# A byte-wide table of message bucket numbers, and one engine instead of two to evict the messages, in a two-stage graph network

**Trace summary.** The page is one execution under the profiler, slowest core; times in us unless marked ns, Lnnn a source line. Parts: engine busy times, 40 slices in busy tenths (PEclk is TensorE's granted clock), DMA queues, the critical chain, the costliest instruction groups (busy, mean ns, idle before and its releaser), DMA issues.

```text
span 4693.6 us, 107364 instructions
## 1 busy us (share of the span) xinstructions
PE 3614.0 (77%) x27568; PEld 2900.4 (62%) x27569; DVE 3208.5 (68%) x8264; ACT 1801.6 (38%) x4389; POOL 2402.4 (51%) x2369
## 2 busy tenths in 40 slices
PE   3589888988976666666668778788778778777876
PEld 1546655656645555555545777775777776777775
DVE  8958777777877777777765665665665665665666
ACT  0015554544521111111113334664333665333665
POOL 2877777777227777777740002772001774000775
PEclk9559888988987778787878999999999999999999
DMA  1111111111023222222331776773776764677676
GB/s 44 37 47 52 48 51 47 47 49 45 8 59 79 75 77 78 76 77 76 79 43 59 214 214 196 203 205 102 214 213 201 203 203 123 191 215 211 194 204 173
DMA packets 675286, 555.19 MB, mean 118 GB/s; under 512 B 160663, under 2 KB 586837, under 8 KB 675230
## 3 DMA queue, kind: packets, MB, share of 16 engines
q0 software_dynamic: 111712, 277.47, 20.8%
q1 hardware_dynamic: 563518, 277.07, 20.6%
HBM read 309.23 MB, written 245.08 MB: 118 GB/s over the span
## 4 chain that ended last, share of the span: by engine, by line
PE 31%; POOL 23%; issue 22%; DVE 19%; DVEq 3%; DMA 1%; ACT 1%; POOLq 0%; ACTq 0%; SPq 0%
PE ps L831 16%; POOL slot_rows L640 12%; PE ps L834 12%; POOL y_sb L651 11%; DVE mid L1631 5%; DVE mid L1647 5%; DVE a_code L1627 2%; DVE iota_h L1627 2%; DVEq L1647 1%; DMA y_sb<-in_x_dram,idx_st 1%; DVE mid L1560 1%; DVEq L402 1%; DVE y_sb L1292 1%; DVE y_sb L1262 0%; PE ps L922 0%
## 5 line engine op out<-in xcount | busy, mean ns | idle before, releaser
L663 POOL DMA_INDIRECT mid<-msgs,block_idx x750 | 724.1, 965 | 1521.9 <-DMA msgs<-mid 1265.1
L831 PE MATMUL ps<-mid 128*128 128x128 f32 (+3 forms) x7668 | 1153.0, 295 | 192.2 <-DVE mid L1647 187.5
L675 ACT ACTIVATE mid<-ps 100x50 f32<-100x50 f32 (+3 forms) x1869 | 760.7, 420 | 1107.2 <-PE ps L834 646.6
L831 PEld LDWEIGHTS ps<-mid 128*128 128x128 f32 (+3 forms) x7668 | 830.7, 175 | 366.3 <-issue 320.3
L651 POOL DMA_INDIRECT y_sb<-in_x_dram,idx_st x808 | 791.9, 980 | 419.3 <-issue 249.6
L640 POOL DMA_INDIRECT slot_rows<-y_sb,row_st x784 | 868.1, 1107 | 264.5 <-issue 237.2
L834 PE MATMUL ps<-y_sb,mid 128*128 x6552 | 786.8, 278 | 229.6 <-DVE mid L1631 222.8
L834 PEld LDWEIGHTS ps<-y_sb,mid 128*128 128x128 f32 x6552 | 748.6, 192 | 269.6 <-issue 269.5
L1647 DVE TENSOR_SCALAR mid<-iota,slot_lo,slot_w 128x128 f32<-128x128 f32 x2250 | 654.4, 365 | 347.2 <-PE ps L831 325.2
L834 PE MATMUL ps<-y_sb 128*128 128x193 f32 x1616 | 441.2, 429 | 267.0 <-DVE mid L1560 186.7
L834 PEld LDWEIGHTS ps<-mid 100*128 100x128 f32 (+2 forms) x1884 | 354.7, 210 | 387.3 <-ACT mid L675 211.3
(11 more groups left out here) (250 smaller groups left out, 3469.4 us busy)
## 6 DMA issues: line engine op xcount, KB each, us to landing
msgs<-mid SPq DMA_DIRECT2D x819, 256.0 KB, 2.6
y_sb<-slot_rows SPq DMA_DIRECT2D x101, 268.0 KB, 3.0
y_sb<-in_edge_attr_dram SPq DMA_DIRECT2D x54, 256.0 KB
y_sb<-in_x_dram,idx_st POOLq DMA_INDIRECT x808, 2.5
slot_rows<-y_sb,row_st POOLq DMA_INDIRECT x784
mid<-msgs,block_idx POOLq DMA_INDIRECT x750, 3.7
y_sb<-in_edge_attr_dram SPq DMA_DIRECT2D x44, 224.0 KB
mid<-codes SPq DMA_DIRECT2D x204, 8.0 KB
```

Of the source, the lines that this page charges most:

```text
L663: nc.gpsimd.indirect_dma_start(out=rows[:, s % RB, :], out_offset=None, in_=msg_blocks, in_offset=bass.IndirectOffsetOnAxis(ap=block_idx[: ...
L675: return nc.scalar.activation(o, i, func, **kw)
L831: return nc.tensor.matmul(o, a, b, start=False, stop=False, skip_group_check=True)
```

**Timings so far.**

| | before |
|---|---|
| time, median of 3 runs | 4693.31 us (4690.52 to 4697.14) |
| the profiled execution | 4695.39 us, span 4693.6 us, granted clock 0.892 |
| TensorE busy, weight loads | 3614.0 us (77%), 2900.4 us (62%) |
| VectorE busy | 3208.5 us (68%) |
| ScalarE busy | 1801.6 us (38%) |
| GpSimd busy | 2402.4 us (51%) |
| share of the chain that ended last | PE 31%, POOL 23%, "issue" 22%, DVE 19% |
| `L834` products of the messages, x6552 | 786.8 us busy, 229.6 us idle before |
| their weight loads, x6552 | 748.6 us busy, 269.6 us idle before (issue 269.5) |
| `L1638` VectorE copies of a bank | 693 ns each |

**Computes.**

```python
# block 0: sums of node and edge features over the incoming edges
msg  = (x @ W_lin + b_lin)[col] + (edge_attr @ W_edge + b_edge)
x    = layernorm(x + relu(segment_sum(msg, row)))
# block 1: three relational layers (8 edge types, mean over each type), relu between them
def rgcn_conv(x, src, dst, etype, W, root, bias):
    seg  = dst * 8 + etype
    sums = segment_sum(x[src], seg);  cnt = segment_sum(1, seg)
    h    = (sums / maximum(cnt, 1)).reshape(n, 8, -1)
    return einsum('nrf,rfo->no', h, W) + x @ root + bias
x    = layernorm(x + rgcn_conv(relu(rgcn_conv(relu(rgcn_conv(x, ...))))))
```

**Modification.** The table `tile_bucket` holds one byte for each tile instead of a 32-bit integer. ScalarE copies all four banks of a quad, and the two counters of copies become one. VectorE no longer copies banks, so its loop over groups makes picks alone and doesn't run three groups ahead of a copy any more.

```diff
-        tile_bucket = sb("tile_bucket", [1, 3, TA3], I32)
+        tile_bucket = sb("tile_bucket", [1, 3, TA3], U8)
...
                 def store_msgs(g, b, n):
-                    done = S["a_taken_act"] if b % 4 else S["a_taken_dve"]
-                    sp.wait_ge(done, taken(l, b % 4, 2 * n + b // 4 + 1))
+                    sp.wait_ge(S["a_taken"], g + (l * AG + 1))
...
-                def take_rest(g, b, n):
-                    if b:
-                        act.wait_ge(S["a_made"], g + (l * AG + 1))
-                        wait_used(act, stored[b], 16 * n + stored_before(l, b))
-                        copy(a_out[:, b, :], ps[:, 2 + b, :]).then_inc(S["a_taken_act"], 1)
-
-                in_turns(act, AG, take_rest, 4)
+                def take_msgs(g, b, n):
+                    act.wait_ge(S["a_made"], g + (l * AG + 1))
+                    wait_used(act, stored[b], 16 * n + stored_before(l, b))
+                    copy(a_out[:, b, :], ps[:, 2 + b, :]).then_inc(S["a_taken"], 1)
+
+                in_turns(act, AG, take_msgs, 4)
...
                         buckets[:] = values(bucket_of, g * BLK, many, NW * R - 1, BUCKET)
                     at = buckets[b * BLK:b * BLK + BLK]
                     pe.wait_ge(S["a_picked"], g + (l * AG + 1))
-                    wait_used(pe, S["a_taken_act"] if b else S["a_taken_dve"], taken(l, b, n))
+                    wait_used(pe, S["a_taken"], g + (l * AG - 3))
...
-                def take_first(g, b, n):
-                    if b % 4 == 0:
-                        dve.wait_ge(S["a_made"], g + (l * AG + 1))
-                        wait_used(dve, stored[b % 4], 16 * (2 * n + b // 4) + stored_before(l, b % 4))
-                        v.tensor_copy(a_out[:, b % 4, :], ps[:, 2 + b % 4, :]).then_inc(S["a_taken_dve"], 1)
-
-                in_turns_led(dve, AG, pick_slots, take_first, 8, 3)
+                in_turns(dve, AG, pick_slots, 8)
```

More of the change, by code:

```diff
@@ L361, in gnn_resnorm @@
                  "n_taken n_stat bn_step stat_begun sd_made rstd_made h_made h_made_act h_turned h_copied "
-                 "y_made y_taken_act y_taken_dve a_picked a_made a_taken_dve a_taken_act "
+                 "y_made y_taken_act y_taken_dve a_picked a_made a_taken "
                  "b_picked b_squared b_picked_act b_used neg_made out_made out_in")
@@ L389, in b_gathered_before @@
             return 16 * l * -(-(NS - b) // RB)
-        def taken(l, b, n):
-            return l * QUADS + n if b == 0 else l * (AG - QUADS) + 3 * (n - 1) + b
         def column(picks, c):
@@ L1104, in _ @@
                 in_turns(pe, AG, make_msgs, 4)
-                pe.wait_ge(S["a_taken_act"], (l + 1) * (AG - QUADS))
-                pe.wait_ge(S["a_taken_dve"], (l + 1) * QUADS)
+                pe.wait_ge(S["a_taken"], (l + 1) * AG)
                 for w in range(NW):
```

**Effect.** The kernel now needs 19.8% more time.

The changed kernel takes 5623.5 us (median of 4 runs, 5616.65 to 5625.33) against 4692.9 us before: a ratio of 1.198, with a 95% interval of 1.196 to 1.200, or 930.6 us more. The profiled execution has a span of 5623.3 us.

What follows compares the result with a forecast made beforehand. The prediction took TensorE to pace the message stages, with the bucket-number load ending each quad's wait. From 4693 us it took 165 us for shorter loads and added 15 us for later stores: 4543 us, within 4520 to 4702 us.

Steps and rivals of the forecast that it cites:

- What ends the wait: Message stage: the load of 16 bucket numbers (median 1.55 us), not VectorE's picks or copy, ends TensorE's idle 1.10 us a quad.
- 16 bytes would cost what four words cost, 0.74 us: Register load in each quad: cost grows with what is fetched, so it falls from 1.55 to 0.74 us.
- The way to the other side: Load priced by number of registers, plus unpacking each byte: 0.2 us more a quad, 4734 us; slower given 0.14.
- room was there: Message stage: ScalarE's four copies of 0.60 us fit the quad of some 4.1 us; VectorE is rid of 0.69 us.
- freeing VectorE alone was worth nothing: Message stage: taking the copy off VectorE gains nothing while the load ends last.
- the saved time off the quad: Message stages: each load falls by 0.81 us, leaving quads of some 4.1 us; 165 us over 204 quads.
- The 15 us set aside for slower stores: Message stages: 15 us given back for stores landing later, with DMA engines used some 85% instead of 71.1%.

**Why the prediction was wrong.**

**The main cause.** The sequencer's load of 16 bucket numbers takes 5.71 us (median) from a table of bytes and 1.55 us from a table of 32-bit words, and TensorE's next products wait for it. Putting the table alone to bytes in the kernel before took that from 4691.4 us to 5647.4 us; putting the table alone back to words in the changed kernel took that from 5623.5 us to 4659.9 us. Over the three layers the loads grew by 846.1 us, while the change lost 930.6 us.

**What ends the wait was read rightly.** The prediction said that TensorE's idle 1.10 us a quad (16 tiles, for which the sequencer loads the bucket numbers at once) was the register load and not the pick that the profile named. That held: in the changed kernel each quad's first product still starts some 0.35 us after the end of a load, only the load is 4.16 us longer, and the profile now calls the same gap "issue". The releaser that it printed before was the last semaphore event ahead of the gap; the load itself is no wait that the profile counts.

**The step that failed: 16 bytes would cost what four words cost, 0.74 us.** The rows behind it were a load of four words (0.74 us), one of six (0.93 us) and one of 16 (1.55 us). In all of them the number of values and the number of bytes grow together, so they can't say which of the two is paid for; the prediction chose bytes. The runs show that values are, and that a value narrower than a word is dearer: in the changed kernel the four values at the end of a layer took 1.47 us at the least and 16 took 5.71 us, by estimate (5.71 - 1.47) / 12 = about 0.35 us for each further one, where words took (1.55 - 0.74) / 12 = about 0.07 us. A table of 16-bit integers gave 5.70 us and 5622.2 us, the same as bytes. Narrowing the table thus saved nothing and made the load of 16 values 3.7 times as long. The Trainium skill, in "Runtime: NRT & Kernel Launch", section "Instruction fetch mechanics", gives about 200 ns a register for the runtime's loads of registers, which the page has coming from HBM, and says nothing of the element's width. Here the table lies in SBUF, the two estimates lie on either side of that figure, and the measured times decide.

**What the rows also held: the DMA traffic.** The prediction took 0.74 and 1.55 us as what the load itself costs. In each layer's first load, before any store runs, 16 words took 1.12 to 1.13 us, 16 bytes 3.80 to 3.81 us, and four words 0.34 to 0.36 us; beside the stores the medians were 1.55, 5.71 and 0.76 us. In a kernel that loaded the same words four times a quad, loads of 16 words took 1.10 us with every engine and the DMA engines idle, and 1.96 us (median) with the DMA engines at least 0.70 busy. No run left the stores out, so this rests on the traces alone; bytes are the dearer either way.

**The way to the other side was named, and priced 20 times too low.** The prediction's rival was a load that goes by the number of registers with work added for each byte, at 0.2 us a quad and 4734 us. It was the right kind of event, but its price was taken from nothing in the profile; by the medians of the load the measured one is 4.16 us a quad. With no row for a load of bytes, there was no bound on that side, and the range of 4520 to 4702 us was not supported.

**A term that was missing: the clock.** The sum had no term for the clock. While the sequencer halts for a load of bytes, TensorE runs out of work and stands idle for about 3 to 5 us in each quad, and in 196 of 204 quads it then runs part of the products at the lower of its two clock levels (1.2 GHz), with matmul records 0.21 us apart in place of 0.11 us. The granted clock of the message stage fell from 0.99 to 0.76 (first layer), a matmul record from 278 to 362 ns on average. That adds far less than the 384 us of longer products suggest, since most of them run under the load: the stretch from a quad's first product to its next load grew from 3.03 to 3.61 us, 89.5 us in all. A kernel with words, in which four loads a quad made a halt of 6.43 us, showed the same (clock 0.71, stretch 3.65 us, 5775.0 us): it is the halt, and not the bytes themselves, that brings the lower clock.

**ScalarE alone: room was there, and the rest was worth more than nothing.** The prediction said that freeing VectorE alone was worth nothing while the load ended last. With words and ScalarE alone the kernel took 4659.9 us, 31.5 us less than before (ratio 0.9933, 0.9916 to 0.9949). The load still ended last; it got shorter, from 1.55 to 1.43 us, which is 22.4 us of it. Why is open: VectorE works during less of the load there (0.95 us against 1.32 us), but that was not tried by itself, and the two kernels with bytes go the other way (5.71 us with 2.11 us of VectorE's work beside the load, 5.82 us with 1.81 us), unless its picks alone count (1.47 and 1.80 us).

**Had the load been as hoped, the forecast would have been too cautious.** With four words loaded a quad (0.76 us) and ScalarE alone, the kernel took 4462.4 us, not 4543 us, and TensorE was busy 199.72 of 200 us of the message stage. The prediction took the saved time off the quad and still left TensorE about 0.3 us idle, although the sequencer comes to the load some 0.8 us before TensorE has finished (before the change: load at 3404.5 us, last product ended at 3405.28 us). With the short load it gets 1.63 us ahead, and the load and the 0.35 us behind it fit under products already handed out. That kernel also does its address arithmetic for four numbers in place of 16, and what share of the gain is due to that is open. The 15 us set aside for slower stores were not seen as a wait of TensorE: in that stretch the DMA engines were 0.96 busy at 282 GB/s and TensorE went on.

**What to carry to other kernels.**

When an instruction's price is read from rows in which two things vary together (here the number of values and of bytes), those rows can't tell which one is paid for, and they set no bound on what a change of only one of them will cost. A gap that the profile ascribes to an engine's semaphore, or to "issue", can be a register load on the waiting engine's own sequencer: look for loads that start before the gap and end with it. Here the load got shorter with fewer values and longer with values narrower than a word; at four words (0.76 us) it ended before the work already handed to TensorE did, and no wait for it was left to see in the first layer.

**What was not expected of the hardware.**

A register load of 16 values took 5.7 us for elements of one byte and of two, and 1.43 to 1.55 us for words. DMA traffic goes with a longer load: 16 words took 1.10 us with the DMA engines idle and 1.96 us with them at least 0.70 busy, and 16 bytes 3.80 us before the stores began. The same load of words took 1.43 us where VectorE's picks were spread over the quad and 1.55 us where they ran in a row beside it; the cause of that is open.
